# Gates times the experts' biases in fp32r parts, a later split of the experts' weights, and new engine orders

**Trace summary.** How to read it: one execution, slowest core, us unless ns; L and a number is a source line. 1 busy time by engine, 2 the same in 40 slices (tenths; PEclk the granted TensorE clock), 3 DMA queues, 4 the chain that set the end, 5 groups by cost and what they waited for, 6 DMA issues and landing times.

```text
span 309.4 us, 7482 instructions; the slowest of 8 cores (303.6 to 309.4 us)
## 1 busy us (share of the span) xinstructions
PE 263.4 (85%) x3276; PEld 193.7 (63%) x3276; DVE 183.2 (59%) x411; ACT 119.4 (39%) x231; POOL 4.8 (2%) x14
## 2 busy tenths in 40 slices
PE   0468968998996798796998999968999989897995
PEld 0357755775464666584656778535767678666884
DVE  2485778657727537606878431387542467849775
ACT  1446467048077454634121865601386401110000
POOL 4000000000000000000000000000000000000000
PEclk9999998559555589988599999987999999999999
DMA  6991000050000000000000000000000000000100
GB/s 127 283 314 48 2 0 3 2 172 2 2 2 2 2 2 3 2 2 0 2 3 0 4 2 0 2 0 2 3 2 2 2 0 19 17 17 1 35 18 34
DMA packets 5888, 8.81 MB, mean 28 GB/s; under 512 B 1844, under 2 KB 4768, under 8 KB 5600
## 3 DMA queue, kind: packets, MB, share of 16 engines
q1 hardware_dynamic: 5408, 8.18, 9.0%
q10 hardware_dynamic: 288, 0.13, 0.3%
q0 software_dynamic: 160, 0.02, 0.0%
HBM read 7.02 MB, written 1.05 MB: 26 GB/s over the span
## 4 chain that ended last, share of the span: by engine, by line
PE 65%; DVE 20%; ACT 7%; DMA 4%; issue 3%; SPq 0%; DVEq 0%; ACTq 0%
PE p L995 25%; PE p L1375 4%; DVE lm L925 4%; DMA w_raw<-in_w_all 4%; PE p L1357 3%; PE p L1297 3%; ACT ring L606 3%; PE p L1346 2%; PE p L1013 2%; DVE res L716 2%; PE p L1216 2%; PE p L1281 2%; PE p L1034 2%; PE p L1206 2%; PE p L1313 2%
## 5 line engine op out<-in xcount | busy, mean ns | idle before, releaser
L716 DVE SCALAR_TENSOR_TENSOR res<-p,gates,res 128x256 f32<-128x256 f32 x64 | 30.8, 483 | 6.9 <-PE p L995 4.5
L925 DVE TENSOR_REDUCE lm<-p 128x4 f32<-128x1024 f32 (+1 forms) x24 | 28.1, 1219 | 9.1 <-PE p L1216 9.1
L588 ACT ACTIVATE split_buf<-p 128x768 f32<-128x768 f32 x32 | 24.2, 808 | 17.6 <-PE p L1357 16.1
L995 PE MATMUL p<-w_h,s_h 128*128 128x256 f32 (+1 forms) x80 | 26.2, 328 | 2.7 <-DVE s_l L798 2.7
L606 ACT ACTIVATE ring<-p 64x512 f32<-64x512 f32 x32 | 18.9, 591 | 24.9 <-PE p L1297 24.6
L995 PE MATMUL p<-w_h 128*128 128x512 f32 x64 | 25.7, 402 | 0.9 <-DVE res L716 0.9
L995 PE MATMUL p<-w_l,s_h 128*128 128x256 f32 (+1 forms) x80 | 25.5, 319 | 0.0
L995 PE MATMUL p<-w_h,s_l 128*128 128x256 f32 (+1 forms) x80 | 25.5, 319 | 0.0
L995 PE MATMUL p<-w_h,w_l 128*128 128x512 f32 x64 | 25.0, 390 | 0.0
L995 PE MATMUL p<-w_l,w_h 128*128 128x512 f32 x64 | 24.9, 389 | 0.0
L995 PEld LDWEIGHTS p<-w_h,s_h 128*128 128x128 f32 x80 | 16.1, 202 | 4.7 <-issue 3.5
(11 more groups left out here) (235 smaller groups left out, 541.2 us busy)
## 6 DMA issues: line engine op xcount, KB each, us to landing
w_raw<-in_w_all SPq DMA_DIRECT2D x4, 512.0 KB, 10.0
w_raw<-in_w_all SPq DMA_DIRECT2D x2, 1024.0 KB, 12.9
res<-in_x_nat SPq DMA_DIRECT2D x2, 512.0 KB, 4.6
out<-res SPq DMA_DIRECT2D x8, 128.0 KB, 1.7
oT<-in_x_win SPq DMA_DIRECT2D x1, 512.0 KB, 6.5
ring<-in_x_win SPq DMA_DIRECT2D x1, 512.0 KB, 12.5
ebias<-ebias SPq DMA_DIRECT2D x1, 256.0 KB, 3.1
pick<-in_c_pick SPq DMA_DIRECT2D x1, 128.0 KB, 6.2
```

The costliest lines, as they stand in the source:

```text
L588: act.activation(ring_l[:, 2 * (m % 2) + s], pb[b][:].rearrange("p (h c) -> p h c", h=2)[:, :, 0:384], ACT.Exp).then_inc(free[b], 1)
L716: v.scalar_tensor_tensor(res[i][:, t, :], pb[b][:, D * k:D * k + D], gates[i][:, 4, t, e:e + 1], res[i][:, t, :], ALU.mult, ALU.add).then_ ...
L925: v.tensor_reduce(dst, src, AX.X, ALU.max).then_inc(free[b], 1)
L995: o = pe.matmul(dst, lhs[a](k), rhs[b](k), start=first and n == 0, stop=n == len(terms) - 1, skip_group_check=not first)
```

**Timings so far.**

- time, median of 3 runs: 309.73 us (309.5 to 312.93)
- profiled execution: 311.24 us, span 309.4 us on the slowest core (303.6 to 309.4)
- TensorE matmuls busy: 263.4 us, 85%
- VectorE, ScalarE busy: 183.2 us (59%), 119.4 us (39%)
- chain that ended last: TensorE 65%, VectorE 20%, ScalarE 7%, DMA 4%, issue 3%
- mean granted clock of TensorE: 0.883

**Task.**

```python
x = x + window_attention(group_norm(x))      # shifted 8x8 windows, 16 heads, cosine scores, position bias
t = tokens(x)
t = t + causal_attention(layer_norm(t))      # 256 tokens an image, 16 heads of 16
t = t + ffn(layer_norm(t))

def ffn(x):                                  # 8 experts, the best 2 of each token
    gates = softmax(einsum("bsh,eh->bse", x, gate_w) + gate_b)
    top_gates, top_idx = top_k(gates, 2)
    expert_out = einsum("bsh,eoh->bseo", x, expert_w) + expert_b
    return (take_along_axis(expert_out, top_idx[..., None], axis=2) * top_gates[..., None]).sum(axis=2)
```

**Change tried.** The gates times biases: the gates go three times, on columns 0, 32 and 64, into a zeroed tile of 128 columns, which is turned (E2t) and copied as fp32r; rows 64 to 71 are then replaced by the low part (E2l). The biases stand on the matching rows: high, low, high. One fp32r matmul a tile (E2s) then sums the three products; before, it was one fp32 matmul. P3, which splits the experts' weights, moves in ScalarE's list from ahead of Ws3.0 to behind Q2a.0, and in VectorE's from ahead of Ws3.0 to behind LOt.0. The M phases of pair 2 stand between the Ws phases of pair 1, the LM phases of pair 2 behind S23.0 to LT2.0. `FILL` changes.

```diff
 "tensor":
-  M0.0 M1.0 M2.0 M3.0 T3.0 Mr.0 Ws0.0 G4q.1 G4k.1 Ws1.0 Wv0.0 M0.1 M1.1 M2.1 M3.1 Ws2.0 Wt0.0 Wv1.0 Ws3.0 Mr.1
-  Wv2.0 Wv3.0 Wt1.0 Wt2.0 Wt3.0 WOt.0 Ws0.1 WOp.0 Ws1.1 Wv0.1 Ws2.1 L1t.0
+  M0.0 M1.0 M2.0 M3.0 T3.0 Mr.0 Ws0.0 G4q.1 G4k.1 Ws1.0 M0.1 Wv0.0 M1.1 M2.1 Ws2.0 Wv1.0 Ws3.0 M3.1 Wt0.0 Mr.1
+  Wt1.0 Wv2.0 Wv3.0 Wt2.0 Wt3.0 WOt.0 Ws0.1 WOp.0 Ws1.1 Wv0.1 Ws2.1 L1t.0
...
-  S13.0 L1t.1 LM2r.0 V12.0 V13.0 S20.0 LT1.0 S21.0 V20.0 S22.0 V21.0 L2.1 S23.0 LM1a.1 V22.0 LM1b.1 LM1c.1 LM2a.1
-  LM2b.1 V23.0 LM1r.1 LT2.0 LM2c.1 LOt.0 S10.1 LOp.0 LM2r.1 S11.1 V10.1 S12.1 V11.1 S13.1 E1a.0 V12.1 V13.1 S20.1
-  LT1.1 S21.1 E1b.0 S22.1 V20.1 V21.1 E1c.0 S23.1 V22.1 X0.0 V23.1 E2s.0 LT2.1 X1.0 LOt.1 X2.0 LOp.1 X3.0 X4.0
-  E1a.1 X5.0 E1b.1 X6.0 E1c.1 X7.0 E2s.1 X0.1 X1.1 X2.1 X3.1 X4.1 X5.1 X6.1 X7.1
+  S13.0 V12.0 LM2r.0 V13.0 S20.0 LT1.0 S21.0 V20.0 S22.0 V21.0 L1t.1 S23.0 V22.0 V23.0 L2.1 LT2.0 LM1a.1 LM1b.1
+  LM1c.1 LM2a.1 LM2b.1 LM1r.1 LM2c.1 LOt.0 S10.1 LM2r.1 S11.1 LOp.0 V10.1 S12.1 V11.1 S13.1 V12.1 E1a.0 V13.1
+  S20.1 LT1.1 S21.1 E1b.0 S22.1 V20.1 V21.1 E1c.0 S23.1 X0.0 E2t.0 V22.1 V23.1 E2s.0 LT2.1 X1.0 LOt.1 X2.0 LOp.1
+  X3.0 X4.0 E1a.1 X5.0 E1b.1 X6.0 E1c.1 X0.1 X7.0 E2t.1 X1.1 E2s.1 X2.1 X3.1 X4.1 X5.1 X6.1 X7.1
 "scalar":
-  Wv0.0 Ws2.0 Wv1.0 P2.0 P3.0 Ws3.0 Mr.1 Wv2.0 G4o.1 Wv3.0 WOt.0
+  G4o.1 Wv0.0 Ws2.0 Ws3.0 Wv1.0 Mr.1 Wv2.0 Wv3.0 P2.0 WOt.0
...
-  S20.0 S21.0 S22.0 Q2a.0 L2.1 S23.0 Q2b.0 LM1r.1
+  S20.0 S21.0 S22.0 L1t.1 S23.0 Q2a.0 P3.0 Q2b.0 L2.1 LM1r.1
 "vector":
-  M2.1 M3.1 Ws1.0 Wt0.0 Ws2.0 P3.0 Ws3.0 Wt1.0 Wt2.0 Wt3.0 P2.0 WOt.0 WOp.0 Ws0.1
+  M2.1 Ws1.0 Ws2.0 M3.1 Ws3.0 Wt0.0 Wt1.0 Wt2.0 Wt3.0 WOt.0 Ws0.1 P2.0 WOp.0
...
-  LM1a.1 LM1b.1 LM1c.1 LM2a.1 LM2b.1 LT2y.0 LM2c.1 LOt.0 LOp.0
+  LM1a.1 LM1b.1 LM1c.1 LM2a.1 LM2b.1 LM2c.1 LOt.0 P3.0 LOp.0
...
-FILL = {("LM1b", 1): 4, ("LM2b", 0): 16, ("S23", 0): 4, ("Ws0", 1): 6, ("Ws1", 0): 2}
+FILL = {("LM1b", 1): 8, ("LM1c", 1): 4, ("LM2a", 0): 12, ("M0", 1): 4, ("M1", 0): 2, ("S10", 0): 2, ("Ws0", 1): 6}
...
                     if phase == "P3":
                         act.activation(g_h[:], graw[:], ACT.Copy).then_inc(w_high, 1)
+                        act.activation(eb_rows[:], eb[:], ACT.Copy).then_inc(eb_high, 1)
...
-                if phase == "E2s":
-                    wait(act, S["p6_full"], at("p6_full", "E2s", i, 1))
-                    wait(act, S["gt_zero"], at("gt_zero", "E0", i, 1))
-                    act.activation(gT[i][0:EXPERTS, :], p6[0:EXPERTS, :], ACT.Copy).then_inc(S["p6_free"], 1)
+                if phase == "E2t":
+                    wait(act, S["p6_full"], at("p6_full", "E2t", i, 1))
+                    act.activation(gT[i][:], p6[:], ACT.Copy).then_inc(S["gt_high"], 1)
...
+                    v.tensor_copy(g_wide[:, :, 0:96].rearrange("p t (c n) -> p t c n", c=3)[:, :, :, 0:EXPERTS],
+                                  gates[i][:, 4].unsqueeze(2).to_broadcast([P, NT, 3, EXPERTS])).then_inc(S["g_wide"], 1)
+                if phase == "E2l":
+                    wait(v, S["gt_high"], at("gt_high", "E2t", i, 1))
+                    v.tensor_tensor(gT[i][64:64 + EXPERTS], p6[64:64 + EXPERTS, :], gT[i][64:64 + EXPERTS].bitcast(F32),
+                                    ALU.subtract).then_inc(S["p6_free"], 1)
...
+                if phase == "E2t":
+                    wait(pe, S["g_wide"], at("g_wide", "E1c", i, 1))
+                    wait(pe, S["p6_free"], at("p6_free", "E2t", i, 0))
+                    for t in range(NT):
+                        o = pe.transpose(p6[:, P * t:P * t + P], g_wide[:, t, :], ident[:])
+                    o.then_inc(S["p6_full"], 1)
                 if phase == "E2s":
...
                     for t in range(NT):
-                        o = pe.matmul(pb[b][:, D * t:D * t + D], gT[i][:, P * t:P * t + P], eb[:], start=True, stop=True)
+                        o = pe.matmul(pb[b][:, D * t:D * t + D], gT[i][:, P * t:P * t + P], eb_rows[:], start=True, stop=True)
```

More of the change, by code:

```diff
@@ L85 @@
 "tensor": """
-        G1.0 G2a.0 G2b.0 G1.1 G3a.0 G2a.1 G2b.1 G3b.0 G3c.0 T1.0 T4.0 T2.0 G3d.0 G3a.1 G3b.1 G4q.0 G3c.1 G4k.0 G3d.1
-        M0.0 M1.0 M2.0 M3.0 T3.0 Mr.0 Ws0.0 G4q.1 G4k.1 Ws1.0 Wv0.0 M0.1 M1.1 M2.1 M3.1 Ws2.0 Wt0.0 Wv1.0 Ws3.0 Mr.1
-        Wv2.0 Wv3.0 Wt1.0 Wt2.0 Wt3.0 WOt.0 Ws0.1 WOp.0 Ws1.1 Wv0.1 Ws2.1 L1t.0 Wv1.1 Ws3.1 Wt0.1 L2.0 Wt1.1 LM1a.0
-        LM1b.0 Wv2.1 LM1c.0 Wv3.1 Wt2.1 Wt3.1 LM2a.0 WOt.1 LM2b.0 LM1r.0 LM2c.0 WOp.1 S10.0 S11.0 V10.0 S12.0 V11.0
-        S13.0 L1t.1 LM2r.0 V12.0 V13.0 S20.0 LT1.0 S21.0 V20.0 S22.0 V21.0 L2.1 S23.0 LM1a.1 V22.0 LM1b.1 LM1c.1 LM2a.1
@@ L91 @@
-        LM2b.1 V23.0 LM1r.1 LT2.0 LM2c.1 LOt.0 S10.1 LOp.0 LM2r.1 S11.1 V10.1 S12.1 V11.1 S13.1 E1a.0 V12.1 V13.1 S20.1
-        LT1.1 S21.1 E1b.0 S22.1 V20.1 V21.1 E1c.0 S23.1 V22.1 X0.0 V23.1 E2s.0 LT2.1 X1.0 LOt.1 X2.0 LOp.1 X3.0 X4.0
-        E1a.1 X5.0 E1b.1 X6.0 E1c.1 X7.0 E2s.1 X0.1 X1.1 X2.1 X3.1 X4.1 X5.1 X6.1 X7.1
+        G1.0 G2a.0 G2b.0 G1.1 T1.0 G3a.0 G2a.1 T2.0 G2b.1 G3b.0 G3c.0 G3d.0 G3a.1 G3b.1 T4.0 G4q.0 G4k.0 G3c.1 G3d.1
+        M0.0 M1.0 M2.0 M3.0 T3.0 Mr.0 Ws0.0 G4q.1 G4k.1 Ws1.0 M0.1 Wv0.0 M1.1 M2.1 Ws2.0 Wv1.0 Ws3.0 M3.1 Wt0.0 Mr.1
@@ new lines @@
+        Wt1.0 Wv2.0 Wv3.0 Wt2.0 Wt3.0 WOt.0 Ws0.1 WOp.0 Ws1.1 Wv0.1 Ws2.1 L1t.0 Wt0.1 Wv1.1 Ws3.1 L2.0 Wt1.1 Wv2.1
+        LM1a.0 LM1b.0 Wv3.1 Wt2.1 Wt3.1 LM1c.0 WOt.1 LM2a.0 LM1r.0 S10.0 LM2b.0 V10.0 S11.0 LM2c.0 WOp.1 S12.0 V11.0
+        S13.0 V12.0 LM2r.0 V13.0 S20.0 LT1.0 S21.0 V20.0 S22.0 V21.0 L1t.1 S23.0 V22.0 V23.0 L2.1 LT2.0 LM1a.1 LM1b.1
+        LM1c.1 LM2a.1 LM2b.1 LM1r.1 LM2c.1 LOt.0 S10.1 LM2r.1 S11.1 LOp.0 V10.1 S12.1 V11.1 S13.1 V12.1 E1a.0 V13.1
+        S20.1 LT1.1 S21.1 E1b.0 S22.1 V20.1 V21.1 E1c.0 S23.1 X0.0 E2t.0 V22.1 V23.1 E2s.0 LT2.1 X1.0 LOt.1 X2.0 LOp.1
@@ L100 @@
-        E1a.0 Q1b.1 S20.1 S21.1 E1b.0 S22.1 E1c.0 S23.1 Q2a.1 E2s.0 Q2b.1 LOt.1 E1n.1 E1a.1 E1b.1 E1c.1 E2s.1
+        G1.0 P1.0 G2b.0 G1.1 G3a.0 G2b.1 T2.0 G3b.0 G3c.0 G3d.0 T2x.0 G3n.0 G3a.1 G3b.1 G4q.0 G4k.0 G3c.1 G3d.1 G4o.0
+        Mr.0 G3n.1 Ws0.0 G4q.1 G4k.1 Ws1.0 G4o.1 Wv0.0 Ws2.0 Ws3.0 Wv1.0 Mr.1 Wv2.0 Wv3.0 P2.0 WOt.0 Ws0.1 Ws1.1 L1n.0
+        Wv0.1 Ws2.1 L1t.0 Wv1.1 Ws3.1 L2.0 Wv2.1 Wv3.1 WOt.1 LM1r.0 S10.0 S11.0 S12.0 Q1a.0 S13.0 L1n.1 LM2r.0 Q1b.0
+        S20.0 S21.0 S22.0 L1t.1 S23.0 Q2a.0 P3.0 Q2b.0 L2.1 LM1r.1 LOt.0 S10.1 S11.1 LM2r.1 S12.1 E1n.0 S13.1 Q1a.1
@@ L101 @@
+        E1a.0 Q1b.1 S20.1 S21.1 E1b.0 S22.1 E1c.0 Q2a.1 S23.1 E2t.0 Q2b.1 LOt.1 E1n.1 E1a.1 E1b.1 E1c.1 E2t.1
     """,
     "vector": """
-        G1.0 G2a.0 G2b.0 P1.0 G3x.0 G1.1 G2a.1 G2b.1 G3x.1 T0.0 T1.0 G3a.0 T4.0 G3b.0 G3c.0 T2.0 G3d.0 G3s.0 G3n.0 G3a.1
-        T3.0 G3b.1 G4b.0 G4q.0 M0.0 G4l.0 G3c.1 M1.0 G3d.1 M2.0 M3.0 T5.0 G3s.1 G3n.1 Ws0.0 G4b.1 G4q.1 G4l.1 M0.1 M1.1
-        M2.1 M3.1 Ws1.0 Wt0.0 Ws2.0 P3.0 Ws3.0 Wt1.0 Wt2.0 Wt3.0 P2.0 WOt.0 WOp.0 Ws0.1 L1n.0 Ws1.1 L1t.0 Ws2.1 Wt0.1
@@ L106 @@
-        Wt1.1 L2.0 Ws3.1 LM1a.0 LM1b.0 LM1c.0 Wt2.1 Wt3.1 LM2a.0 WOt.1 LM2b.0 LM2c.0 WOp.1 L1n.1 L1t.1 LT1y.0 L2.1
-        LM1a.1 LM1b.1 LM1c.1 LM2a.1 LM2b.1 LT2y.0 LM2c.1 LOt.0 LOp.0 E1n.0 E1a.0 LT1y.1 E1c.0 E2y.0 LT2y.1 X0.0 X1.0
-        LOt.1 X2.0 LOp.1 E1n.1 X3.0 X4.0 E1a.1 X5.0 E1c.1 X6.0 X7.0 E2y.1 X0.1 X1.1 X2.1 X3.1 X4.1 X5.1 X6.1 X7.1
+        G1.0 G2a.0 G2b.0 P1.0 G3x.0 G1.1 T1.0 G2a.1 G2b.1 T0.0 G3x.1 G3a.0 T2.0 G3b.0 G3c.0 G3d.0 G3s.0 G3n.0 T4.0 G3a.1
+        G3b.1 G4b.0 G4l.0 G4q.0 G3c.1 G3d.1 T3.0 M0.0 M1.0 M2.0 M3.0 G3s.1 T5.0 G3n.1 Ws0.0 G4b.1 G4q.1 G4l.1 M0.1 M1.1
@@ L109 @@
+        M2.1 Ws1.0 Ws2.0 M3.1 Ws3.0 Wt0.0 Wt1.0 Wt2.0 Wt3.0 WOt.0 Ws0.1 P2.0 WOp.0 L1n.0 Ws1.1 L1t.0 Ws2.1 Wt0.1 Wt1.1
+        L2.0 Ws3.1 LM1a.0 LM1b.0 Wt2.1 Wt3.1 LM1c.0 WOt.1 LM2a.0 LM2b.0 LM2c.0 WOp.1 L1n.1 LT1y.0 L1t.1 L2.1 LT2y.0
+        LM1a.1 LM1b.1 LM1c.1 LM2a.1 LM2b.1 LM2c.1 LOt.0 P3.0 LOp.0 E1n.0 E1a.0 LT1y.1 E1c.0 E2l.0 E2y.0 LT2y.1 X0.0 X1.0
+        LOt.1 X2.0 LOp.1 E1n.1 X3.0 X4.0 E1a.1 X5.0 X6.0 E1c.1 X0.1 E2l.1 X7.0 E2y.1 X1.1 X2.1 X3.1 X4.1 X5.1 X6.1 X7.1
     """,
     "gpsimd": """
-        P3.0 E0.0 E0.1
+        P3.0 E0.0
@@ L152 @@
 PER = {
-    "p6_full": dict(G2a=1, G4k=1, Mr=1, Wv0=1, Wv1=1, Wv2=1, Wv3=1, L2=1, LM1r=1, LM2r=1, V11=1, LT1=1, V21=1, LT2=1, E1b=1, E2s=1),
-    "p6_free": dict(G2a=1, G4k=1, Mr=1, Wv0=1, Wv1=1, Wv2=1, Wv3=1, L2=1, LM1r=1, LM2r=1, V11=1, LT1=1, V21=1, LT2=1, E1b=1, E2s=1),
+    "p6_full": dict(G2a=1, G4k=1, Mr=1, Wv0=1, Wv1=1, Wv2=1, Wv3=1, L2=1, LM1r=1, LM2r=1, V11=1, LT1=1, V21=1, LT2=1, E1b=1, E2t=1),
+    "p6_free": dict(G2a=1, G4k=1, Mr=1, Wv0=1, Wv1=1, Wv2=1, Wv3=1, L2=1, LM1r=1, LM2r=1, V11=1, LT1=1, V21=1, LT2=1, E1b=1, E2t=1),
     "p7_full": dict(G2b=1, G4k=1, Wv0=1, Wv1=1, Wv2=1, Wv3=1, L2=1, V13=1, LT1=1, V23=1, LT2=1, E1c=1),
@@ L174 @@
     "e_var": dict(E1n=1), "e_seed": dict(E1n=1), "e_norm": dict(E1n=4), "e_xh": dict(E1a=1),
-    "g_exp": dict(E1c=1), "g_ready": dict(E1c=1), "gt_zero": dict(E0=1),
+    "g_exp": dict(E1c=1), "g_ready": dict(E1c=1), "g_wide": dict(E1c=1), "gt_high": dict(E2t=1),
```

(39 more changed lines are left out.)

**Predicted.** The prediction took the chain of waits as the bound, touched in two places: 3.7 (splits) + 3.1 (fp32r biases) + 1.2 (copy's wait) - 2.0 (causal maxima) = 6.0 us, so 303.7 us, range 297 to 309.5 us.

**Effect.** Faster: a run takes 5.4% less time than it did.

The kernel after takes 294.42 us (median of 4 runs) against 310.63 us for the kernel before on the same chip: a ratio of 0.9457, with a 95% interval of 0.9393 to 0.9521, so 5.4% faster. One of its four runs, at 314.22 us, fell into a slower state that these kernels show at times, and the ratios here leave such runs out. The profiled execution took 294.58 us, with spans of 284.9 to 292.8 us on the eight cores.

A forecast was written before the change was run, and what follows sets the result against it.

The forecast's parts named there:

- The granted clock can move this a few microseconds either way.: Whole kernel: TensorE's granted clock could shift the forecast a few microseconds up or down; not a term of the sum.
- the idle 3.67 us: Pair 1's attention scores, 94 to 102 us: TensorE busy 4.33 us at clock 0.50, so idle for 3.67 us.
- the moved maxima: Pair 2's maxima as filling at pair 1's scores; with the splits about 90 us later, some 3.7 us back.
- The splits off the scores' path, 3.7 us.: Pair 1's attention scores wait for the experts' weight split; moving it about 90 us later gives some 3.7 us back.
- such a later wait: Where the moved split lands: whatever a later wait takes is deducted from the 3.7 us; no size given.
- The biases as fp32r, 4.3 us with the wait for the copy.: Gates times biases, both pairs: fp32r matmuls save 3.1 us, the filled wait for ScalarE's copy 1.2 us.
- the wait for the copy: ScalarE copy ahead of gates times biases: its wait, filled by other matmuls, saves 0.59 us a pair, 1.2 us.
- the shadow of other work: Gates times biases: the extra VectorE subtraction lies in the copy's wait, filled by other matmuls; no separate cost.
- Pair 2's causal maxima in a row, 2 us lost.: Pair 2's causal maxima nearly in a row: 14.9 us of VectorE with too little TensorE work; 2 us charged, estimated.

**Why the prediction was wrong.**

The prediction was 303.7 us, in a range of 297 to 309.5 us; the kernel takes 294.42 us. The direction was right, the size was not: 6.0 us were forecast and 16.2 us measured.

**The main cause** is TensorE's granted clock in the stretch of the window scores, between the position-bias table and pair 1's output projection. Before, the matmuls of pair 2's window maxima stood in one block there; within that block the clock fell to 0.50, its lower level of 1.2 GHz, and stayed there nearly to the projection: 0.50 to 0.53 on all eight cores from 76 to 106 us. In the kernel after, a phase of pair 1 stands behind the first of the four maxima, pair 1's last scores ahead of the fourth, and filling matmuls ahead of them all; there the clock was 0.73 to 1.00. The stretch went from 55.9 to 46.7 us (medians of the cores) with TensorE's busy time falling by 10.1 us and its idle time not falling at all.

Two runs show it from both sides. Giving the kernel before only this stretch's new order, its filling matmuls and the later splits brought 55.9 down to 45.0 us at a clock of 0.85, and the time to 302.04 from 308.79 us; the later splits alone left the time as it was. Putting only the maxima back into a block raised the time ratio to the kernel before from 0.9457 to 0.973, with the clock of the stretch down from 0.84 to 0.70 and TensorE busy 5.0 us longer.

Three things stay open. About 8 of the 10.1 us lie behind the first matmul of pair 2's maxima (31.6 to 23.5 us of busy time); the rest lies ahead of it, where the clock rose sooner on most cores (on core 0 it was back at 1.00 from 62 us on, before from 70 us on), and no run tells why. Of the order and the filling, which holds the clock is not settled: without six filling matmuls the one time was 297.24 us. And the block lowers the clock mostly, not always: with the splits later alone, one core of eight ran it and kept 0.82 over the stretch.

Point by point:

- *"The granted clock can move this a few microseconds either way."* This is the step that failed: the clock was given no term in the sum. The row that the idle time was read from, 94 to 102 us, showed TensorE busy for 4.33 us at a clock of 0.50, and that is a price: in the same trace four matmuls of 512 columns took 1.86 us at 0.50 and 1.03 us at 1.00, and 64 small ones 1.13 and 0.82 us. The prediction took the idle 3.67 us from that row and left the clock in the margin. What the runs put in its place is 10.1 us of busy time. The prediction also named the moved maxima only as filling; with the filling matmuls, their place was the larger lever.
- *The splits off the scores' path, 3.7 us.* Beside the new order a cost of this size is there: putting the splits back raised TensorE's idle time in the stretch from 6.9 to 10.7 us, which is 3.8 us, and the time ratio from 0.9457 to 0.9696. That the sizes meet is in part luck, as the 3.7 us were read at the lower clock, and from before to after the idle time of the stretch did not fall (6.0 and 6.9 us). As an effect of its own the term was wrong: moved alone in the kernel before, the splits changed nothing (ratio 0.9992, 0.9957 to 1.0028). The stretch was 2.8 us shorter, and 2.5 us came back where the 4.40 us of VectorE now stood on the chain. The prediction named such a later wait, but gave it no number.
- *The biases as fp32r, 4.3 us with the wait for the copy.* The matmuls became shorter nearly as forecast, 2.01 us to 0.72 us for pair 1, where 0.47 us was the forecast. Done alone this part measured 1.9 us (ratio 0.9938, 0.9909 to 0.9968). The two stretches it touches, from pair 1's gates on, were 4.1 us shorter in that run by the medians, but the slowest core's span gained less (309.4 to 308.1 us) than the median one (306.3 to 302.8 us). Also, the wait for the copy was not filled for pair 1 in that run: 0.61 us of copy and then 0.70 us of the new subtraction stood on the chain, where the prediction had the subtraction in the shadow of other work. In the kernel after, neither stands there. Alone, the term was about twice too large for the metric. The Trainium skill, "FP8 and Floating Point Precision", section "TensorE Precision Notes", says that true FP32 takes four passes through the array; the rows agree, 2.01 us for four matmuls against 0.47 us at the fp32r rate of 0.118 us each.
- *Pair 2's causal maxima in a row, 2 us lost.* No such loss shows: they hold the chain for 7.11 us before and after, and from pair 2's projection to pair 1's gates the kernel after is 3.1 us shorter, with the later splits in it, and as much shorter with the splits put back early. No run undid this order or its filling alone, so what shortened that part stays open.
- *Left out.* The table's transposes begin 3.1 us earlier (54.8 to 51.7 us). All four kernels with the new early lists have it (51.0 to 52.1 us) and the four without don't (54.2 to 55.1 us); which phase of those lists gives it was not tested. The whole change moves early phases too (T1.0 ahead of G3a.0 in TensorE's list, for one), which the cut diff does not show, and the prediction had no term for them.

The Trainium skill, "TensorE: Matmul & The Clock Gate", section "Part 1: The HAM clock gate", says that "the default state is throttled, and activity releases the throttle". Two levels are in this trace too (0.50 and 1.00), but a row's busy time did not tell which one it had: 25.17 us of 30 us at 0.51 before, 23.83 us of 30 us at 1.00 after.

**What to carry to other kernels.**

Read the granted clock of the stretch that a diff touches as a term of the sum: if the rows show 0.50 while TensorE is busy, ask what work went just before the clock fell, and whether the change breaks that work up. Read it on every core: one core can keep the clock where seven lose it. Two changes in one place may need each other: here later splits were worth nothing alone and some 7 us beside the new order. Long work that is moved off one path must be priced where it lands; the same split cost 4.40 us on the chain behind one order and nothing behind another.

**What the runs showed of the hardware.**

Cores that run the same program can part mostly by the clock. With six filling matmuls fewer, the spans of one execution ran from 283.5 us at a mean clock of 0.963 to 295.4 us at 0.908, both on cores 0 to 3, so within one die. Of the 11.9 us between these two, 8.2 lie in the stretch from the table to pair 1's projection, 43.9 us at 0.84 and 52.1 us at 0.62, with 919 and 922 matmuls. In the kernel before all eight cores were at 0.50 to 0.53 from 76 to 106 us.

TensorE can be busy in every row while its clock falls and stays low. Before, the maxima of pair 2 on core 0 ran from 75 to 82 us. The rows of 2 us from 72 to 76 us were busy for 1.42 and 1.30 us at a clock of 1.00; from 76 us on, up to 88 us, they were busy for all of their 2 us, and the clock went to 0.62 between 76 and 78 us and stayed at 0.50 to 110 us. After, on the same core, three of the four maxima ran between 70 and 75 us, most of them at 1.00, with four filling matmuls of 512 columns ahead of them, and the clock was at 0.50 from 76 to 92 us only. Nor did every row with idle time come before a fall: on core 4 of the kernel after the rows from 66 to 68 us and from 80 to 82 us were busy for 1.29 and 0.67 of 2 us, and the clock stayed at 1.00.
